# Zero matmuls in the pauses of TensorE

**Trace summary.** One profiled execution on the slowest core, in us unless ns is written; L12 is line 12 of the kernel. 1 busy time (PEld: TensorE's weight loads), 2 busy tenths in 40 slices (PEclk: granted clock), 3 DMA queues, 4 the chain that ended last, 5 costly groups with the idle time before them and its releaser, 6 DMA issues. The chain is left out here.

```text
span 2580.8 us, 29914 instructions
## 1 busy us (share of the span) xinstructions
PE 2141.7 (83%) x10649; PEld 851.2 (33%) x10649; DVE 1481.4 (57%) x3042; ACT 1345.0 (52%) x1923; POOL 832.4 (32%) x909
## 2 busy tenths in 40 slices
PE   6798967779999886678999987777899998677889
PEld 2232422224433342223443333222443324322243
DVE  6562557756556266675655435777665634577552
ACT  2345447973244545795224543688423454378922
POOL 1112124543411313552331221355232211145534
PEclk7899857778999896677999987667899998676789
DMA  5200231004310023100620012110051002301012
GB/s 147 66 14 12 72 99 35 2 1 123 97 28 1 18 80 85 36 1 13 157 59 20 2 50 83 48 36 1 27 153 41 20 2 83 89 10 36 1 53 87
DMA packets 67845, 128.31 MB, mean 50 GB/s; under 512 B 11396, under 2 KB 24836, under 8 KB 63076
## 3 DMA queue, kind: packets, MB, share of 16 engines
q1 hardware_dynamic: 67696, 126.40, 17.8%
HBM read 109.99 MB, written 15.20 MB: 49 GB/s over the span
## 5 line engine op out<-in xcount | busy, mean ns | idle before, releaser
L1267 DVE TENSOR_REDUCE mx<-ps 128x1 f32<-128x512 f32 (+3 forms) x992 | 612.5, 655 | 377.8 <-PE ps L607 246.9
L1015 ACT ACTIVATE pr<-ps 128x1024 f32<-128x1024 f32 (+3 forms) x672 | 515.8, 805 | 407.6 <-PE ps L677 407.0
L604 PE MATMUL ps<-kop,qop 72*128 72x512 bf16 (+6 forms) x1248 | 430.1, 378 | 110.3 <-DVE mx L1267 68.7
L677 PE MATMUL ps<-qop,kop 75*128 75x512 bf16 (+7 forms) x1344 | 412.1, 370 | 118.0 <-DVE wb L1329 41.6
L1558 POOL TENSOR_SCALAR_AFFINE_SELECT pr<-pr 128x512 f32<-128x512 f32 x224 | 144.9, 647 | 739.8 <-ACT pr L1015 739.1
L723 PE MATMUL ps<-pr,vt 128*32 128x512 f32 (+3 forms) x2688 | 339.5, 582 | 8.4 <-POOL pr L1558 7.8
L1076 ACT ACTIVATE pr<-ps 128x512 f32<-128x512 f32 x224 | 133.8, 598 | 341.9 <-PE ps L832 278.3
L604 PEld LDWEIGHTS ps<-kop,qop 72*128 72x128 bf16 (+1 forms) x1248 | 129.4, 106 | 443.5 <-DVE mx L1267 256.8
L677 PEld LDWEIGHTS ps<-qop,kop 75*128 75x128 bf16 (+1 forms) x1344 | 121.9, 105 | 357.1 <-ACT pr L1015 116.7
L842 PE MATMUL ps<-pr,w_down 128*128 128x512 f32 x384 | 196.5, 598 | 4.1 <-POOL pr L1549 4.1
L829 PE MATMUL ps<-hT,w_gate 128*128 128x512 f32 x384 | 196.2, 592 | 0.2 <-DVE on L1494 0.2
(11 more groups left out here) (313 smaller groups left out, 3089.1 us busy)
## 6 DMA issues: line engine op xcount, KB each, us to landing
wb<-gates_scratch SPq DMA_DIRECT2D x192, 256.0 KB, 3.4
kop<-kparts_scratch SPq DMA_DIRECT2D x32, 576.0 KB
qop<-qparts_scratch SPq DMA_DIRECT2D x96, 192.0 KB
on<-hmax_scratch SPq DMA_DIRECT2D x8, 1024.0 KB, 5.6
kparts_scratch<-on SPq DMA_DIRECT2D x12, 256.0 KB, 2.9
qparts_scratch<-on SPq DMA_DIRECT2D x12, 256.0 KB, 4.5
qparts_scratch<-wb SPq DMA_DIRECT2D x12, 192.0 KB
kparts_scratch<-wb SPq DMA_DIRECT2D x12, 192.0 KB
```

The costliest lines, as they stand in the source:

```text
L604: mm = pe.matmul(o, qop[0:k, slot(l, u), j, qb * P:(qb + 1) * P], kop[0:k, slot(l, u), j, k0:k0 + wd], start=True, stop=not diag)
L677: mm = pe.matmul(o, kop[0:k, slot(l, u), 2 * pair + j, kb * P:(kb + 1) * P], qop[0:k, slot(l, u), 2 * pair + j, q0:q0 + wd], start=True, s ...
L1015: nc.scalar.activation(pr[:, g % 3, 2 * pair:2 * pair + 2, o0:o0 + wd], ps[:, bank:bank + 2, o0:o0 + wd], ACT.Exp).then_inc(a.exps, 1)
L1267: ins_ = nc.vector.tensor_reduce(mx[:, nth(l, u) % 2, j0:j0 + heads, qb, col % 2], ps[:, bank, 0:heads * wd].rearrange("p (j n) -> p j n", ...
```

**Old kernel.**

- device time, 3 runs: 2574.24 us (2572.2 to 2577.46)
- the profiled execution: 2583.2 us, span 2580.8 us, mean granted clock 0.84
- TensorE matmuls busy: 2141.7 us (83%), 10649 instructions
- VectorE busy: 1481.4 us (57%)
- ScalarE busy: 1345.0 us (52%)
- GpSimd busy: 832.4 us (32%)

**Computes.**

```python
h = _layernorm(x) * (1 + ca) + sa
x = x + ga * _L0_attn_ref(h, ...)   # 16 heads of 8, V 512 wide: x + gelu(softmax(QK + mask) V) @ Wf + bf
h = _layernorm(x) * (1 + cb) + sb
x = x + gb * _L0_ffn_ref(h, ...)    # shared expert of 256 + 2 of 8 experts of 128 by a router
# layer 1 with its own modulation
h = _layernorm(x) * (1 + ca) + sa
x = x + ga * _L1_attn_ref(h, ...)   # rotary q, k; 6 softmax heads, 4 hyperbolic, 6 cosine; y @ proj_w.T
h = _layernorm(x) * (1 + cb) + sb
x = x + gb * _L1_ffn_ref(h, ...)    # shared expert of 256 + 4 of 16 gated experts, chosen in groups
return x
```

**Patch.**

`idle(bank, times)` issues matmuls of a 128x128 block of zeros against 512 columns into a PSUM bank that is overwritten later. It is called before the first turn of norm 1 (3 times) and norm 3 (14), before the second turn of every norm (9), ahead of the wait for GpSimd's rows in the preparation (36), ahead of the wait for the operands of the hyperbolic heads (22), and ahead of the wait for gelu at the Wf product (13). The zeros lie in the buffer of the mask, which is cleared once its transpose has been taken.

```diff
--- before.py
+++ after.py
@@ -322,6 +322,7 @@
         weight("maskt", [P, P], ins["maskt"])
         weight("c", [P, 2 * B], ins["c"])
         cols = w["cols"]
+        zeros = w["maskt"][:].bitcast(BF16)[:, 0:P]
 
         C_BK, C_BF, C_PB, C_QS, C_COS, C_BV = 0, 1, 2, 4, 5, 8
 
@@ -505,9 +506,17 @@
                     if t % 4 == 3:
                         mm.then_inc(done, 1)
 
+            def idle(bank, times):
+
+                for _ in range(times):
+                    pe.matmul(ps[:, bank, :], zeros, identb[:].unsqueeze(1).broadcast_to([P, 4, P]),
+                              start=True, stop=True)
+
             def layer_norm(n, b):
+                idle(4, (None, 3, 0, 14)[n])
                 turn_tiles(lambda t: xT(b)[:, t * P:(t + 1) * P], 0, ln_tok[n],
                            (lambda t: pe.wait_ge(x_for[n], t // 4 + 1)) if n < 3 else None)
+                idle(4, 9)
                 turn_tiles(lambda t: xn[:, t, :], 2, ln_back[n],
                            lambda t: pe.wait_ge(ln_norm[n], t + 1))
 
@@ -574,6 +583,8 @@
                                        w["v"][:], start=True, stop=True)
                         if t % 4 == 3:
                             mm.then_inc(a.vps, 1)
+                    pe.wait_ge(ss_cl, 2)
+                    idle(0, 36)
                     pe.wait_ge(t_parts, 1)
                     for side in range(2):
                         if side:
@@ -596,6 +607,8 @@
                         u, j0, heads, p = what
                         qb, k0, wd, _ = PIECES[p]
                         if (j0, p) == (0, 0):
+                            if is_hyp(l, u):
+                                idle(0, 22)
                             pe.wait_ge(a.ops[u], OPS_HYP if is_hyp(l, u) else OPS)
                         k = K_HYP if is_hyp(l, u) else PAIRS
                         diag = k0 + wd == (qb + 1) * P
@@ -789,6 +802,7 @@
                                   stop=True).then_inc(a.final, 1)
                 else:
                     pe.wait_ge(a.exps, 2 * NS * UNITS)
+                    idle(2, 13)
                     if b == 0:
                         pe.wait_ge(s_late, late)
                     for c in range(NC):
@@ -1944,7 +1958,8 @@
                     nc.vector.tensor_scalar(xin[:, t, :], xin[:, t, :], mv[:, t, 0:1], sd[:, 1, t:t + 1],
                                             ALU.subtract, ALU.mult).then_inc(ln_norm[0], 1)
                 modulation(0)
-                nc.vector.tensor_copy(maskqk[:], ps[:, 6, P:2 * P])
+                link(nc.vector.tensor_copy(maskqk[:], ps[:, 6, P:2 * P]))
+                nc.vector.memset(zeros, 0.0)
                 for c in range(NC):
                     nc.vector.tensor_copy(chunk(xT(0), c), ps[:, c, :])
                 gate_sign(0)
```

**After the run.** Run time stayed within half a per cent, down by 0.38%.

The changed kernel takes 2563.9 us (median of 20 runs, 2550.87 to 2583.99) against 2574.19 us before (20 runs, 2566.92 to 2581.52). The ratio is 0.9962, with an interval of 0.9947 to 0.9976: about 10 us faster (6 to 14).

The account below looks back on a forecast made before the run. Bound by chains in which TensorE pauses, then restarts at half clock. Per batch, 8.5 us gained less 3.7 lost leaves 4.8, 19 us over four: 2574 becomes 2555 us, range 2532 to 2578.

Parts of the forecast that it names:

- The Wf product: Product behind the wait for gelu: 8.80 us, where 16 steps at full clock need 6.9, so 1.9 us gained.
- Norm 1 to the gates of the first FFN: First FFN: router products halve from 3.42 us, shared products speed up, gates then wait for VectorE; together about 2.8 us gained.
- The q products: First q product and its partner each save 1.9/2 us: 1.8 us before VectorE becomes the bound.
- The 36 and the 22 in the preparation: Layer 1 preparation: 36 take 7.9 us of a 9.94 us wait; transposed operands and maxima pieces gain perhaps 2 us.
- The 14 at the batch's start: Norm at batch start: 14 matmuls delay transposes, costing 3.1 to 6.2 us, say 4.2; 0.5 us comes back.
- The 9 in norm 3: Norm at batch start: no cost named for these; most zero matmuls were said to fit the pauses.
- The rival: Whole kernel: clock stays at half through the filler, nothing gained; 2622 us, with half of that 2598; chance of slower 0.12.

**Why the prediction came out right, and which of its terms did not.**

**The main cause, shown.** The zero matmuls at the Wf product, in norms 1 and 2 and in the preparation of layer 1 save about 29 us (21 to 37): with these alone the kernel took 0.9887 of the time before (0.9857 to 0.9918). Real products behind a wait then run at the full clock; the Wf products took 7.13 us instead of 8.80, and the router products behind norm 1 2.09 us instead of 3.42. The zero matmuls in norm 3, the norm at the start of a block, take about 19 of these back: with them the ratio is 0.9962 (0.9947 to 0.9976), and 0.0075 x 2574 us = 19 us (an estimate from the two intervals: 10 to 28). Alone, the 14 ahead of the first turn cost 11.5 us (ratio 1.0045) and the 9 behind it 6 us (ratio 1.0025), together 17.5 us. What is left is 10 us, 2574.2 to 2563.9 us.

**The forecast** was 2555 us with a range of 2532 to 2578 us: 34 us gained outside norm 3, 15 us lost in it. Measured were 29 and 19. The direction and the two opposed terms held. Both seem off by 4 to 5 us in the same direction, which makes the 9 us between 2555 and 2564, but that is less than their intervals. That 29 came near 34 is in part luck: the four places of gain measure 2.3 + 1.5 + 0.9 + 0.2 = 4.9 us per batch in the traces, 20 us in all and not 34, as the items below say.

- **The Wf product, said to gain 1.9 us.** First Wf matmul to residual went from 11.0 to 8.7 us in every batch of every kernel that had the 13 zeros. Gain 2.3 us. Right.
- **Norm 1 to the gates of the first FFN, said to gain 2.8 us.** This term was too large: it gained 1.5 us (17.8 to 16.3 us on the mean of five kernels). The forecast took the clock to be up throughout, with VectorE's routing as the next bound. In 10 of the 20 batches of kernels with zeros in norm 1 the clock was still at half for 6.8 us between residual and gates (10.2 us before); TensorE was still the bound in nine of them, and the gates came at 16.8 to 17.0 us. In nine it was at half for 3.4 us, and the gates came at 15.5 to 15.9 us, right when VectorE had ended. In one the clock never fell, but three clashes of VectorE with GpSimd made the routing late, the gates waited 2.75 us and came at 16.6 us.
- **The q products, said to gain 1.8 us.** Residual to the transposes of GpSimd's rows takes 32.1 to 32.3 us in 10 of the 16 batches of kernels with zeros in norm 2, and 32.7 to 34.2 us (33.7 on average) in 13 of the 16 without. So some 1.5 us are gained where the clock stays up, and 0.9 us on the mean of all 16. In three batches of either group it took 36.2 us or more: the clock fell in the stretch of the head and token sums (products of 512 and of 4 columns), TensorE reached the first value product 24.0 to 24.3 us behind the residual instead of 20.1 to 22.2, and GpSimd's rows, and with them the transposes, came some 12 us behind that product in every batch. Two of those batches fell into the profiled execution of the changed kernel. They are as frequent with the zeros as without.
- **The 36 and the 22 in the preparation, said to bring 2 us.** This step failed. The clock was full at the transposes, but fell again within the pieces (of the 11 to 14 us from the first piece to the first scores, 6 to 11 us were still at half clock). Transposes to first scores took 18.4 to 19.4 us with them and 18.8 to 19.4 us without, some 0.2 us less on the mean. Leaving both out changed the ratio from 0.9962 to 0.9975, 3 us in total, which the intervals separate neither from nothing nor from the 8 us that were forecast; it is the stage that speaks against them. TensorE's rows in the pieces show waits for VectorE's maxima; that these pace the stage is argued from them, not tested. In the three batches in which GpSimd's rows were latest the 36 overran their wait, by 0.2 to 0.5 us.
- **The 14 at the batch's start, said to cost 4.2 us less 0.5.** The delay was 4.4 us in the trace of the changed kernel (6.0 instead of 1.5 us from the residual to the first turn) and 3.4 us with the 14 alone (4.9 instead of 1.5), of which 0.4 us came back, all of it in the last block. Right: they stand where TensorE has no data to wait for, and in the first three blocks everything behind them comes later by as much.
- **The 9 in norm 3, put at nothing.** This step failed: what they would cost was not seen at all. They fit their wait, and cost 6 us all the same. With a faster TensorE the shared expert's products reach GpSimd earlier (its first product starts 14.4 to 15.0 us behind the residual instead of 16.3 to 16.7), so that GpSimd's 1.26 us products run in the midst of VectorE's routing, and in each of the first three blocks three VectorE instructions took 1.2 us instead of 0.2 us. The gates there come 22.3 to 22.6 us behind the residual instead of 21.0 to 21.3 before; in the last block, without an attention woven in, they come earlier, 19.8 instead of 21.8 us, and the stage loses nothing. In those three blocks TensorE waits 3.4 to 3.6 us for them instead of 0.7 us at most, the clock falls in that wait, and the products behind it, which TensorE does bound, start at half speed. The stage took 125.7 us with the 9 and 123.4 us without, on the mean of the four. That the clashes and the clock together are the cause is read from the rows; no run held GpSimd's products back. The page "SBUF — State Buffer" of the Trainium skill, section "Who interferes with whom", says that a VectorE instruction with two SBUF inputs contends with a GpSimd instruction that reads SBUF; the rows agree, 1.17 to 1.22 us against 0.22 us. It was not these alone: instructions with one input (TENSOR_SCALAR on 16 and 64 columns) took 1.20 to 1.28 us as well when a GpSimd product ran.
- **The rival, half clock through all the zeros and 2598 to 2622 us,** did not come. The 460 zero matmuls were busy for 112.0 us in all, 0.24 us each, near the 0.22 us of the full clock. The granted clock was at half for about 686 us of the changed kernel's profiled execution against about 826 us before (estimates from the mean clocks 0.867 and 0.84). The page "TensorE: Matmul & The Clock Gate" of the Trainium skill, section "HAM oscillation — how this bites in real kernels", holds that waits of TensorE bring the clock down and that the work behind them then runs cold; the window behind norm 1 agrees, 0.52 without zeros in the wait and 1.00 with them.

**Left open.** How the 29 us divide. Wf with norm 1 alone measured 10 us (4 to 16) where their stages show 15, norm 2 would add some 4 by its stage and the preparation about 1 (0 to 3 by the times); the rest may be noise, or lie in the two attentions. The attention behind norm 3 varies by up to 8 us per batch with the moments at which the clock falls. The attention of layer 1 took 215.5 to 218.7 us on the mean in the four kernels with zeros in norm 2, and 217.3 to 219.4 us in the four without; whether the zeros do that is not shown. No run isolated norm 2.

**What to carry to other kernels.**

Zeros in a pause pay only if the real work behind the pause is bound by TensorE until the next wait. Ask which engine releases that next wait: if it is another one, a faster TensorE reaches it early, waits longer and loses the clock there, and may bring forward work that clashes with the engine that everything waits for. Never put zeros where TensorE could already do real work, and judge each place by a run with that place alone left out, as the sum hid a loss of about 19 us behind a gain of about 29.

**What the runs showed of the hardware.**

- A 512-column bf16 zero matmul took 0.21 us at a clock of 1.00 and 0.43 us at 0.50 (14 of them took 3.18 us in one kernel, and 4.58 us where the clock rose on the way).
- Small VectorE instructions took 1.0 to 1.3 us instead of some 0.2 us when they began just as a GpSimd product of 1.26 us on 512 columns had begun, those with two inputs (1.17 to 1.24 us on 64 columns, 1.24 and 1.30 us on 32) and those with one (1.21 us on 64 columns, 1.28 us on 16, 1.02 us on 4).
- The clock also fell while the rows show TensorE busy: in the second batch of the changed kernel it was 0.53 over 10 us in which TensorE was busy for 9.71 us, with head sums, token sums of 4 columns and value products among the work; in the trace of before that stretch of the batch ran at 1.00 (TensorE busy for 7.34 us of 10). Such draws are the likely reason why the same program took 2550.87 to 2583.99 us in 20 runs.
